# Decay logarithms by a scan, block inverses in place and spread over four turns, key scaling on GpSimd

## The diff under test

- The row decays of a chunk (8 heads x 128) are transposed on TensorE, copied by ScalarE, stored to a small table in memory and read back into all 128 partitions. A scan on VectorE over 1024 elements, with a running maximum against a `restart` tile that holds 0 on the diagonal and -1e30 elsewhere, gives the decay logarithms (`span`) from which ScalarE takes the exponentials. The products with `before` and the mask `hide`, and ScalarE's `gb`, go. The early stages take one more turn (`LOOK` 13).
- The lanes work in place on one tile (two of them in turn, no copy into a second tile ahead), with signs changed, on rows and columns exchanged; the 30 steps are spread over the four turns: 8, 8, 7 and 7 steps.
- The key scaling (`exk`, `kd`) and the fading of the state (`s1`) move from VectorE to GpSimd; the scale comes from the last column of the decays, so one small sum on TensorE goes.

The parts of the diff that carry this:

```diff
-        gb = m.sb("gb", [P, H, P])
+        gT = m.sb("gT", [H, 2, P])
+        gg = m.sb("gg", [P, H, P])
+        restart = m.sb("restart", [P, H, P])
+        span = m.sb("span", [P, H, P])
+        lb = m.sb("lb", [P, 2, H])
+        on = m.sb("on", [P, 1])
...
-        lane_a = m.sb("lane_a", [P, TR, TR])
-        lane_x = m.sb("lane_x", [P, TR, TR])
+        lane = m.sb("lane", [P, 2, TR, TR])
...
+                def store_decays(w):
+                    if w.begun(F - 2):
+                        sp.wait_ge(*VD.after(w.at(F - 2), "span"))
+                        held(sp, passed_sp)
+                    sp.wait_ge(*SF.after(w.at(F), "gT"))
+                    held(sp, passed_sp)
+                    sp.dma_start(d["decays"][w.buf(F, 2)], gT[:, w.buf(F, 2)]).then_inc(grow_out, 16)
+
+                def spread_decays(w):
+                    sp.wait_ge(*VD.after(w.at(F - 1), "span"))
+                    held(sp, passed_sp)
+                    sp.wait_ge(grow_out, w.at(F).of(16, 16))
+                    held(sp, passed_sp)
+                    sp.dma_start(flat(gg), d["decays"][w.buf(F, 2)].rearrange("h i -> (h i)").partition_broadcast(P)).then_inc(gg_in, 16)
...
+                def scaled_keys(w):
+                    p, b = w.at(L), w.buf(L, 2)
+                    pool.wait_ge(*GL.after(w.at(L - 1), "exk"))
+                    held(pool, passed_pool)
+                    nc.gpsimd.tensor_copy(on[:], keep["goes_on"][:, bass.ds(w.at(L + 1).of(1, 0), 1)]).then_inc(*GL.done("on"))
+                    pool.wait_ge(*GL.after(p, "on"))
+                    pool.wait_ge(*SE.after(p, "dec1"))
+                    held(pool, passed_pool)
+                    nc.gpsimd.tensor_scalar(exk[:, b].rearrange("p (q n) -> p n q", n=2), dec[:, w.buf(L, NB), :, P - 1].rearrange("p (n q) -> p n q", n=2), on[:], None, ALU.mult).then_inc(*GL.done("exk"))
+                    pool.wait_ge(*GL.after(p, "exk"))
+                    pool.wait_ge(*xl_in.after(w.at(L, 2), b))
+                    if w.begun():
+                        pool.wait_ge(*TC.after(w.at(), "s"))
+                    held(pool, passed_pool)
+                    nc.gpsimd.tensor_tensor(heads(kd[:, b]), heads(xk[:, b, 0:DIM]), over_c(exk[:, b]), ALU.mult).then_inc(*GL.done("kd"))
+
+                def faded_state(w):
+                    pool.wait_ge(*VC.after(w.at(), "s"))
+                    pool.wait_ge(*VL.after(w.at(1), "gselB"))
+                    held(pool, passed_pool)
+                    nc.gpsimd.tensor_tensor(s1[:], state[:], over_c(gsel[:, w.buf(1, 2)]), ALU.mult).then_inc(*GC.done("s1"))
...
-                def lanes(w, ahead, rows, first=False):
-                    g = group(w, ahead)
-                    if first:
-                        dve.wait_ge(*SX.after(g, "init"))
-                        diagonal = lane_x[:].rearrange("p i j -> p (i j)")[:, 0:TR * TR:TR + 1]
-                        nc.vector.memset(diagonal, 1.0).then_inc(*VX.done("diag"))
+                def lanes(w, ahead, rows):
+                    g, odd = group(w, ahead), (w.t + ahead) // 4 % 2
+                    y = lane[:, odd]
+                    if rows[0] == ROWS[0]:
+                        dve.wait_ge(lanes_in, g.of(16, 16))
+                        nc.vector.memset(y.rearrange("p j i -> p (j i)")[:, 0:TR * TR:TR + 1], -1.0).then_inc(*VX.done("diag"))
                     for j in rows:
                         n = TR - 1 - j
-                        part = lane_p[:, 0:n * j].rearrange("p (i c) -> p i c", c=j)
+                        part = lane_p[:, 0:n * j].rearrange("p (c i) -> p c i", i=n)
                         dve.wait_ge(*VX.after(g, "diag" if j == ROWS[0] else f"x{j - 1}"))
-                        nc.vector.tensor_tensor(part, lane_a[:, j, j + 1:TR].unsqueeze(2).to_broadcast([P, n, j]),
-                                                lane_x[:, j, 0:j].unsqueeze(1).to_broadcast([P, n, j]), ALU.mult).then_inc(*VX.done(f"p{j}"))
+                        nc.vector.tensor_tensor(part, y[:, j, j + 1:TR].unsqueeze(1).to_broadcast([P, j, n]),
+                                                y[:, 0:j, j].unsqueeze(2).to_broadcast([P, j, n]), ALU.mult).then_inc(*VX.done(f"p{j}"))
                         dve.wait_ge(*VX.after(g, f"p{j}"))
-                        below = lane_x[:, j + 1:TR, 0:j]
-                        nc.vector.tensor_tensor(below, below, part, ALU.subtract).then_inc(*VX.done(f"x{j}"))
+                        beyond = y[:, 0:j, j + 1:TR]
+                        nc.vector.tensor_tensor(beyond, beyond, part, ALU.subtract).then_inc(*VX.done(f"x{j}"))
...
+                def spans(w):
+                    dve.wait_ge(gg_in, w.at(F).of(16, 16))
+                    dve.wait_ge(*SE.after(w.at(E), "dec1"))
+                    nc.vector.tensor_tensor_scan(flat(span), flat(gg), flat(restart), -30000.0, ALU.add, ALU.max).then_inc(*VD.done("span"))
...
                     begun, phase = w.begun(), w.t % 4
-                    share = {0: (range(1, 5), range(5, 9), range(9, 13), 4), 1: (range(13, 18), range(18, 23), range(23, TR - 1), 3)}.get(phase)
-                    if share and not w.begun(share[3]):
-                        share = None
+                    ahead = {3: 5, 0: 4, 1: 3, 2: 2}[phase]
+                    share = {3: ((), (), (), range(1, 9)),
+                             0: ((), range(9, 12), range(12, 15), range(15, 17)),
+                             1: ((), range(17, 20), range(20, 22), range(22, 24)),
+                             2: (range(24, 27), range(27, TR - 1), (), ())}[phase] if w.begun(ahead) else ((),) * 4
+                    if share[0]:
+                        lanes(w, ahead, share[0])
                     if begun:
                         rows(w)
-                    if share:
-                        lanes(w, share[3], share[0])
+                    if share[1]:
+                        lanes(w, ahead, share[1])
                     if begun:
                         advance(w)
-                    if share:
-                        lanes(w, share[3], share[1])
+                    if share[2]:
+                        lanes(w, ahead, share[2])
                     if begun:
                         outputs(w)
-                    if share:
-                        lanes(w, share[3], share[2])
+                    if share[3]:
+                        lanes(w, ahead, share[3])
                     if w.begun(L):
                         scales(w)
-                    if phase == 3 and w.begun(5):
-                        lanes(w, 5, (), True)
                     if w.begun(E):
                         key_grams(w)
                     if w.begun(L):
                         query_grams(w)
-
-                give_credit(dve, VE, VX, VL, VC)
+                    if w.begun(F):
+                        spans(w)
...
-                def decay_columns(w):
-                    p, b = w.at(G), w.buf(G, 2)
-                    act.wait_ge(*xe_in.after(w.at(G, 2), b))
-                    act.wait_ge(*TE.after(w.at(G - 1), "diff1"))
-                    for n in range(2):
-                        for q in range(4):
-                            col = KEY_G + 2 * q + n
-                            last = nc.scalar.activation(gb[:, 4 * n + q], k["at_or_after"][:], ACT.Copy, scale=xe[:, b, col:col + 1])
-                        last.then_inc(*SE.done(f"gb{n}"))
-
-                def key_rows(w):
-                    act.wait_ge(*TE.after(w.at(E), "k"))
-                    act.wait_ge(*TC.after(w.at(E - NK), "kq"))
-                    nc.scalar.copy(flat(kT[:, w.buf(E, NK)]), e_[1][:]).then_inc(*SE.done("kT"))
+                def turned_rows(w):
+                    act.wait_ge(*TF.after(w.at(F), "k"))
+                    if w.begun(F - 2):
+                        act.wait_ge(grow_out, w.at(F).of(16, -16))
+                    nc.scalar.copy(gT[:, w.buf(F, 2), 1:P], e_[0][0:H, 1:P]).then_inc(*SF.done("gT"))
+                    act.wait_ge(*TC.after(w.at(F - NK), "kq"))
+                    nc.scalar.copy(flat(kT[:, w.buf(F, NK)]), e_[1][:]).then_inc(*SF.done("kT"))
+                    nc.scalar.copy(lb[:, w.buf(F, 2)], xe[:, w.buf(F, 2), KEY_LB:KEY_G]).then_inc(*SF.done("lb"))
 
                 def decays(w, n):
                     p, b = w.at(E), w.buf(E, 2)
-                    act.wait_ge(*TE.after(p, f"diff{n}"))
+                    act.wait_ge(*VD.after(p, "span"))
+                    act.wait_ge(*SF.after(p, "lb"))
                     act.wait_ge(*VL.after(w.at(E - NB), f"pm{n}"))
+                    act.wait_ge(*GL.after(w.at(E - NB), "exk"))
                     for q in range(4):
-                        col = KEY_LB + 2 * q + n
-                        last = nc.scalar.activation(dec[:, w.buf(E, NB), 4 * n + q], quads(e_[n][:])[:, q], ACT.Exp, bias=xe[:, b, col:col + 1])
+                        h = 2 * q + n
```

(100 more changed lines are left out.)

54 lines of the change are left out of this document (24 added, 30 removed).

## What the kernel has to compute

```python
def step(S, x):
    qt, kt, vt, bt, gt = x
    S = S * jnp.exp(gt)[..., None, None]
    kv = jnp.einsum('bhk,ebhkv->ebhv', kt, S)
    delta = (vt[None] - kv) * bt[..., None]
    S = S + kt[None, :, :, :, None] * delta[..., None, :]
    ot = jnp.einsum('bhk,ebhkv->ebhv', qt * scale, S)
    return (S, ot)
```

## Baseline

| What | Value |
| --- | --- |
| median of the runs | 7476.2 us |
| profiled execution, time and span | 7465.34 us, 7463.7 us |
| TensorE (PE) busy over the span | 5498.1 us, 74% |
| VectorE (DVE) busy | 3666.5 us, 49% |
| ScalarE (ACT) busy | 2457.4 us, 33% |
| GpSimd (POOL) busy | 2469.7 us, 33% |
| delta rule, 4400 to 4800 us: PE, DVE, ACT, POOL busy | 367.70, 249.74, 226.81, 61.83 us |
| the same stretch: granted TensorE clock | 0.92 |
| state updates (L1648) in 4500 to 5000 us | 27, so a turn of about 18.5 us |

### Profiler output for the unedited kernel

One profiled execution on the slowest core, in us unless ns is written; L12 is line 12 of the kernel. 1 busy time (PEld: TensorE's weight loads), 2 busy tenths in 40 slices (PEclk: granted clock), 3 DMA queues, 4 the chain that ended last, 5 costly groups with the idle time before them and its releaser, 6 DMA issues. The chain is left out here.

```text
span 7463.7 us, 140915 instructions
## 1 busy us (share of the span) xinstructions
PE 5498.1 (74%) x46453; PEld 3594.7 (48%) x46453; DVE 3666.5 (49%) x7795; ACT 2457.4 (33%) x5711; POOL 2469.7 (33%) x2470
## 2 busy tenths in 40 slices
PE   5788700255699999940298989999999999996666
PEld 5344300011244444420177777777777777773222
DVE  4355403532454444440156666666666556564554
ACT  1111100011233333310255555555555555552111
POOL 4322375511244444426411111111111111115776
PEclk6899955555799999975688999998999888897888
DMA  1333344433333333320144444444444344444444
GB/s 28 87 92 93 89 132 117 135 128 128 126 128 125 125 126 125 124 66 1 36 109 112 117 116 113 116 114 115 114 120 116 106 107 109 116 113 140 150 150 142
DMA packets 902168, 822.38 MB, mean 110 GB/s; under 512 B 635662, under 2 KB 637635, under 8 KB 901458
## 3 DMA queue, kind: packets, MB, share of 16 engines
q1 hardware_dynamic: 742799, 490.43, 21.3%
q0 software_dynamic: 148384, 303.83, 14.8%
q10 hardware_dynamic: 10400, 20.48, 0.7%
HBM read 477.21 MB, written 336.53 MB: 109 GB/s over the span
## 5 line engine op out<-in xcount | busy, mean ns | idle before, releaser
L1229 PE MATMUL tokens_p_w<-tokens_w,tokens_xT 128*125 128x512 f32 x2560 | 1142.7, 600 | 0.0
L1595 POOL DMA_INDIRECT delta_xv<-values,delta_idx_l x162 | 158.4, 978 | 2010.4 <-DVE delta_s L1642 2009.8
L1229 PEld LDWEIGHTS tokens_p_w<-tokens_w,tokens_xT 128*125 128x125 f32 x2560 | 472.6, 190 | 548.4 <-issue 548.4
L1719 ACT ACTIVATE delta_gb<-all_at_or_after,delta_xe 128x128 f32<-128x128 f32 x1360 | 415.8, 392 | 341.6 <-DMA delta_xe<-keys,delta_idx_e 341.6
L1818 PE MATMUL delta_e<-all_ident,delta_xe 128*128 128x128 f32 x676 | 130.6, 324 | 501.9 <-DMA delta_xe<-keys,delta_idx_e 308.0
L1733 ACT ACTIVATE delta_dec<-delta_e,delta_xe 128x128 f32<-128x128 f32 x1352 | 385.0, 368 | 265.8 <-PE delta_e L1826 265.8
L1630 DVE TENSOR_TENSOR delta_lane_x<-delta_lane_x,delta_lane_p 128x30 f32<-128x30 f32 (+2 forms) x1230 | 408.4, 332 | 42.9
L1626 DVE TENSOR_TENSOR delta_lane_p<-delta_lane_a,delta_lane_x 128x30 f32<-128x30 f32 (+2 forms) x1230 | 406.3, 330 | 34.8
L2101 PE MATMUL out_p_y<-out_w,out_xT 128*125 128x512 f32 x640 | 377.8, 745 | 59.4 <-ACT out_xT L2114 59.4
L1825 PE MATMUL delta_e<-delta_gb,all_before 128*128 128x512 f32 x676 | 419.8, 708 | 0.2 <-ACT delta_gb L1719 0.2
L1672 DVE TENSOR_TENSOR delta_bm<-delta_e,delta_dec 128x512 f32<-128x512 f32 x338 | 216.6, 683 | 376.5 <-PE delta_e L1831 367.6
(11 more groups left out here) (351 smaller groups left out, 11802.0 us busy)
## 6 DMA issues: line engine op xcount, KB each, us to landing
o<-delta_o SPq DMA_DIRECT2D x160, 256.0 KB, 2.4
values<-tokens_row SPq DMA_DIRECT2D x80, 500.0 KB
within<-delta_bm SPq DMA_DIRECT2D x672, 32.0 KB, 1.6
delta_lane_a<-within SPq DMA_DIRECT2D x42, 512.0 KB
inv<-delta_lane_x SPq DMA_DIRECT2D x41, 512.0 KB, 2.6
invT<-delta_lane_t SPq DMA_DIRECT2D x41, 512.0 KB, 3.6
agg<-edges_blank SPq DMA_DIRECT2D x1, 20882.8 KB
delta_U<-invT SPq DMA_DIRECT2D x648, 32.0 KB
```

Source lines behind the costliest of these rows:

```text
L1229: last = nc.tensor.matmul(p_w[j][b][0:TP, :], xT[:, b, c], w[:, j, c], start=c == 0, stop=c == KC - 1)
L1719: last = nc.scalar.activation(gb[:, 4 * n + q], k["at_or_after"][:], ACT.Copy, scale=xe[:, b, col:col + 1])
```

## On the chip

Run time went up by 11.0%.

The kernel after the change takes 8304.12 us (median of 4 runs, 8285.56 to 8312.6) against 7474.94 us for the kernel before on the same chip: a ratio of 1.110, 95% interval 1.108 to 1.113. Nearly all of the added time lies in the delta rule: it ran from about 3,660 to 6,760 us of the span and now runs to about 7,570 us. The profiled run has a span of 8283.8 us.

A forecast was written before the change was run, and what follows sets the result against it. The prediction took TensorE to set the delta rule's pace, with VectorE able to hold it up. A mean turn of 17.5 us instead of 18.3 gave 160 x 0.8 = 130 us less: 7350 us, range 7150 to 7550.

The forecast's parts named there:

- Four products gone, some 2.7 us of TensorE a turn: Delta rule, TensorE: four 128x512 products at 0.71 us and the mask products behind them go, pipelined some 2.7 us a turn.
- The scan takes 2.3 us: VectorE, between the masking and the next turn's `rows`: scanning 1024 elements at 2.1 ns each adds an estimated 2.3 us.
- The scan makes TensorE wait about 2.3 us: Ahead of the solve: TensorE's saving of 1.3 us there becomes a wait for VectorE of about 2.3 us.
- a quiet turn stays near 16.6 us: Delta rule: a turn in which TensorE never waits long, 16.9 us before, was to stay near 16.6 us.
- the mean turn takes 17.5: Delta rule: a mean turn of 17.5 us instead of 18.3, the gain coming from spreading the lanes.
- No turn has 18 lane steps any more, and the half clock behind it goes: VectorE's 30 lane steps spread out: the 20.1 us turns with 18 steps, and TensorE's half clock after them, disappear.
- The named way to the other side: Delta rule: waiting for the scan drops TensorE to half clock in most turns, 19.5 us each, 7670 us; slower given 0.27.

## Review

### Why the prediction was wrong

**The main cause.** The change made the kernel 829 us slower (8304.1 against 7474.9) in two shares of nearly equal size, both measured alone on the kernel before. Cutting its 128x512 products on TensorE to 8 columns and leaving out the mask products behind them, and nothing else, makes it 373 us slower: TensorE then spends most of the delta rule at half clock (mean granted clock 0.64 in place of 0.90). Putting an unused scan of 1024 elements in front of the next turn's `rows`, and nothing else, makes it 361 us slower: TensorE waits 1.9 us a turn ahead of the solve. Together that is 734 of 829 us, if the two simply add. The other way round, the changed kernel without its scan takes 7968 us, and it is still 493 us slower than before; part of that is a wait of 0.9 us a turn for gathered keys (85.5 us in 91 turns), which isn't there with the scan (0.2 us in 84 turns).

The trade shows in the turns of 4400 to 6400 us. A turn's length times its mean granted clock says roughly how long it would take at full clock, waits included. A spell is a stretch at half clock, with the clock read in slices of 0.5 us:

| Kernel | time, us | turns | us a turn | clock | product, us | spells | mean us of one |
| --- | --- | --- | --- | --- | --- | --- | --- |
| before | 7474.9 | 107 | 18.7 | 0.90 | 16.8 | 49 | 7.8 |
| before, products cut to 8 columns | 7851.7 | 94 | 21.3 | 0.64 | 13.6 | 90 | 15.9 |
| before, scan put in | 7851.7 | 95 | 21.1 | 0.86 | 18.1 | 84 | 6.5 |
| after | 8304.1 | 84 | 23.8 | 0.62 | 14.8 | 80 | 19.2 |
| after, without the scan | 7967.5 | 91 | 22.0 | 0.65 | 14.3 | 74 | 18.8 |
| after, scan moved, gathers a turn earlier | 7800.8 | 97 | 20.6 | 0.72 | 14.8 | 55 | 20.6 |

Taking the products out of the kernel before saved about what the prediction counted (16.8 to 13.6 us at full clock, of which some 0.8 us is less waiting), and the clock took back more than that. The spells say how: the wait that the scan brings makes TensorE fall to half clock more often, but with the 512-column products in the turn it is soon back; without them it falls without a long wait too, and stays there twice as long and more.

**Four products gone, some 2.7 us of TensorE a turn.** The work did go. The step that failed is the one behind it: the sum priced what stays nearly as if at full clock. The prediction had the fall in clock only as a consequence of long waits, and so expected the half clock to shrink with the lanes spread. The run with the products cut shows that no long wait is needed: TensorE's rows are 96% busy there, with the longest wait ahead of the solve at 0.7 us, and the clock is 0.64.

This differs from the plain reading of the Trainium skill, page "TensorE: Matmul & The Clock Gate", section "What's actually happening", which has 2.4 GHz for a busy and 1.2 GHz for an idle engine. Its two levels agree with the clock here, which rests at 1.00 or 0.50; "busy" in it isn't the busy time of a profile row, as the 96% at a clock of 0.64 shows.

**The scan takes 2.3 us.** Right: 2281 ns, from rows of 80 and 128 elements. The Trainium skill, page "DVE: opcode table, instruction layouts, handler registers and perf-mode slots", section "Datapath and trigger behaviour", says that the built-in scan runs at half throughput. The traces agree: 2.1 ns an element (1024 against 128 elements: 2281 - 408 ns over 896), against 1.0 ns for an elementwise operation of the kernel before (`bm` with 512 elements against the state update with 256: 683 - 420 ns over 256).

**The scan makes TensorE wait about 2.3 us; a quiet turn stays near 16.6 us, the mean turn takes 17.5.** The wait was sized right, 2.4 us a turn (200.3 us in 84 turns). The length of the turn was not: 23.8 us in the mean, for 76% of it goes at half clock, against 20% before. The sum also took 18.3 us for a turn before; the trace has 18.7.

**No turn has 18 lane steps any more, and the half clock behind it goes.** This was to bring the gain, 0.8 us a turn. The long wait at the end of those turns did go: TensorE waited 112.9 us for `bm` in 2000 us before, and in the new kernel not at all. But the half clock was then no matter of a few turns: 80 spells in 84 turns of the new kernel, 13.5 us or longer each.

**The named way to the other side** (the wait for the scan drops TensorE to half clock in most turns: 19.5 us a turn, 7670 us) had the side and the sign of it, and was too low by 634 us. It took the wait as the only cause. A similar wait put into the kernel before left the clock at 0.86; it is without the 512-column products that most of a turn goes by at half clock.

**What products put back do.** Two unused 128x512 products a turn, set into the wait, made the changed kernel 336 us faster, and set behind the update they cost nothing to speak of (8315.9 against 8304.1 us); in a turn looked at, the clock came back as they ended, and over 2000 us it rose from 0.62 to 0.71. Where the scan and the gathers had been moved first, two such products near the old places cost 65 us (7866.2 against 7800.8): the clock rose from 0.72 to 0.77 only, and why no further isn't shown.

**What stays open.** Some 95 us of the 829 are neither the products nor the scan, taken alone; the lanes in place, GpSimd's new work and the broadcast weren't tried one by one. That the products raise the clock of the kernel before is shown; that putting them back restores the changed kernel is not, for there they brought 0.77 and not 0.90. Why the products that remain run at half clock, and what in the old ones, or in the mask products behind them, kept it up, isn't settled by these runs.

### What to carry to other kernels

Before you take work off TensorE, find out at which clock the rest would run without it: a product that fills TensorE for long can pay for itself by the clock that all behind it gets. Price each stretch as work divided by granted clock, and test the removal alone, with the products cut short and nothing else changed; here that one change gave the sign. And an operation added to an engine belongs where that engine waits: the same scan cost 315 us less ahead of the scales, just before VectorE waits for TensorE's key products (3.0 us in a turn of the changed kernel), than in front of `rows`, where TensorE waits for VectorE.

### What the runs showed of the hardware that was not expected

- TensorE with 96% busy rows of small products ran at a mean granted clock of 0.64; with the 512-column products among them it was 0.90.
- In a turn looked at, the clock went from 0.50 to 1.00 as two long products whose results nothing uses ended, near the middle of the turn; without them it stayed at 0.50 until some 4 us before the next wait.
- With a scan put in front of `rows`, the kernel before fell to half clock 84 times in 2000 us in place of 49, for 6.5 us in the mean; the changed kernel, without the 512-column products, fell 80 times, for 19.2 us.
- With the scan out of the way, the gathered keys came late: 116.2 us of waiting in 92 turns, in a kernel whose DMA share was 0.45. Issued a turn earlier they caused no wait, and the kernel took 7800.8 in place of 7989.2 us.
